# Entry layers of a twelve-layer attention kernel: keys written directly, folds through the value bank, loads on SyncE

### Which function is being tuned?

```python
x = x + attention(x, ctx; one head of 128)             # "first attention": ctx is 32 x 64, softmax over 32 tokens
for six layers:                                        # _L1, weights stacked
    tn = ln(x, g, b); x = x + mha(tn, tn, 16 heads of 64, mask) @ sa_ow + sa_ob     # self: softmax over 512 keys
    tn = ln(x, g, b); x = x + mha(ctx, tn, 16 heads of 64) @ ca_ow + ca_ob          # cross: 32 context tokens
    tn = ln(x, pg, pb); x = x + relu(tn @ w1 + b1) @ w2 + b2                        # feed-forward, 512 wide
x = layernorm(x + attention(x, ctx; softmax over the 512 queries), eps=1e-6) * gamma + beta   # "second attention"
for six layers: the same as above, other weights       # _L3
```

### What was edited?

- In the two entry layers the KA fills are written by ScalarE and VectorE straight into K, as KB is, and no DMA places them. The fills run in the order T0, the first KA, the four Q, the other KA, V, KB.
- The folds of the entry layers leave the tables. They are made in the bank PV, which holds the products with the values during the steps: FK and FT after the first attention, FM, FX and FN after the second, third and fourth KA; at layer 6, FK, FT and FM in steps 4 to 6 of the tail before, FX and FN within the second attention. The queries of the second tile take the places in steps 2 to 6.
- The projections of the context are split from the query product and made ahead of it. The first attention's weights are issued by ScalarE at the start; the masks are converted behind the layer norm.
- GpSimd finds the inverse deviations of four tiles in one pair of instructions in the entries. The second attention's layer norm uses two fused instructions for each tile.
- The weight loads of the later layers are issued by SyncE: during a layer, the feed-forward weights of that layer at step 1 and the next layer's weights at steps 2 and 7 (8 and 9 in an entry layer).
- Many places in the tables move by a few slots for all layers.

```diff
+LOADS = ((2, 7), (8, 9))
...
-            "T1": (430, 430, 240), "CS": (510, 510, 278), "CP": (1010, 840, 511), "CO": (1111, 930, 533),
...
+            "T1": (430, 430, 210), "CS": (520, 510, 278), "CP": (1010, 840, 510), "CO": (1111, 930, 535),
...
-            ("K", 2): 11, ("K", 3): 211, ("K", 4): 398, ("V", 0): 31, ("V", 1): 131, ("Q", 1, 0): 512,
-            ("Q", 1, 1): 898, ("Q", 1, 2): 691, ("Q", 1, 3): 1011, ("Q", 2, 0): 1111, ("Q", 2, 1): 1411,
-            ("Q", 2, 2): 1491, ("Q", 2, 3): 1633, ("Q", 3, 0): 1751, ("Q", 3, 1): 1910, ("Q", 3, 2): 2031,
-            ("Q", 3, 3): 2411,
+            ("K", 2): 94, ("K", 3): 211, ("K", 4): 338, ("V", 0): 94, ("V", 1): 131, ("Q", 2, 0): 1083,
+            ("Q", 2, 1): 1411, ("Q", 2, 2): 1491, ("Q", 2, 3): 1643, ("Q", 3, 0): 1751, ("Q", 3, 1): 1912,
+            ("Q", 3, 2): 2031, ("Q", 3, 3): 2410,
         },
         "entry": {
-            ("FK",): 232, ("FT",): 332, ("FM",): 432, ("FX",): 532, ("FN",): 632,
+            ("Q", 1, 0): 231, ("Q", 1, 1): 331, ("Q", 1, 2): 431, ("Q", 1, 3): 531,
         },
         "ahead": {
...
-            "RS": (325, 225, 140), "S1": (330, 300, 140), "M1": (337, 339, 140), "N1": (421, 421, 180),
...
+            "RS": (224, 223, 140), "S1": (330, 308, 142), "M1": (337, 339, 150), "N1": (418, 421, 180),
...
 def entry_fills(g):
 
     keys, values = ahead_fills(g)
-    return ([("T0", g, t) for t in range(QT)] + keys + values + [("Q", g, 0, i) for i in range(NQ)]
+    return ([("T0", g, t) for t in range(QT)] + keys[:1] + [("Q", g, 0, i) for i in range(NQ)] + keys[1:] + values
             + [("KB", g, i) for i in range(2)])
+
+
+FOLDED_IN_TAIL = {4: "FK", 5: "FT", 6: "FM"}
+FOLDED_AFTER = {("KA", 0, 1): "FM", ("KA", 0, 2): "FX", ("KA", 0, 3): "FN"}
 
...
         @block.sync
         def _(sp):
+            sp.dma_start(ctx_sb[:, :], ctx).then_inc(ld_ctx, 16)
             sp.dma_start(t_sb[:, :, :], x.rearrange("(q p) d -> p q d", p=128)).then_inc(ld_in, 16)
-            sp.dma_start(ctx_sb[:, :], ctx).then_inc(ld_in, 16)
-            sp.dma_start(w0_sb[:, :, :], w0).then_inc(ld_w0, 16)
-            sp.dma_start(w0kv_sb[:, :, :], w0kv).then_inc(ld_w0, 16)
-            sp.dma_start(cols0_sb[:, :], cols0).then_inc(ld_w0, 16)
-            sp.dma_start(rows0_sb[:, :, :], rows0.partition_broadcast(128)).then_inc(ld_w0, 16)
-            sp.dma_start(norm_sb[:, :, :], norms).then_inc(ld_w0, 16)
+            sp.dma_start(norm_sb[:, :, :], norms).then_inc(ld_norm, 16)
             sp.dma_start(first_sb[:, :, :], first.partition_broadcast(128)).then_inc(ld_first, 16)
+            sp.dma_start(ckv_sb[:, :, :], ckv[0]).then_inc(ld_c, 16)
+            sp.dma_start(cqo_sb[:, :, :, :], cqo[0]).then_inc(ld_c, 16)
+            sp.dma_start(wk_sb[:, :, :].rearrange("p n (h d) -> p (n h) d", h=2), wk[0][:, :, 0, :]).then_inc(ld_wk, 16)
+            sp.dma_start(wq_sb[:, 0, :, :], wq[0]).then_inc(ld_wq, 16)
+            sp.dma_start(wv_sb[:, :], wv[0]).then_inc(ld_wv, 16)
             sp.dma_start(cap[:, :, :].bitcast(I32), mask.rearrange("(q p) k -> p q k", p=128)).then_inc(ld_mask, 16)
             sp.dma_start(cm_sb[:, :], cmask.partition_broadcast(128)).then_inc(ld_mask, 16)
-            sp.dma_start(wk_sb[:, :, :].rearrange("p n (h d) -> p (n h) d", h=2), wk[0][:, :, 0, :]).then_inc(ld_wk, 16)
-            sp.dma_start(wv_sb[:, :], wv[0]).then_inc(ld_wv, 16)
-            sp.dma_start(ckv_sb[:, :, :], ckv[0]).then_inc(ld_c, 16)
-            sp.dma_start(cqo_sb[:, :, :, :], cqo[0]).then_inc(ld_c, 16)
-            sp.dma_start(wq_sb[:, 0, :, :], wq[0]).then_inc(ld_wq, 16)
...
                 for name in entry_fills(g):
-                    if name[0] == "KA":
-                        place_keys(name)
                     if name[0] == "Q":
                         place_queries(name)
+                if g:
+                    load_feedforward(g)
+
+            def load_feedforward(g):
+
+                wait_read(sp, ("FO", g - 1, QT - 1))
+                sp.dma_start(ffw_sb[:, :, :], ffw[g]).then_inc(ld_ff, 16)
+                sp.dma_start(cols_sb[:, :], cols[g]).then_inc(ld_ff, 16)
+                sp.wait_ge(bias_added[QT - 1], BIAS[("T0", g, QT - 1) if goes_on(g - 1) else ("T2", g - 1, QT - 1)])
+                sp.dma_start(rows_sb[:, :, :], rows[g].partition_broadcast(128)).then_inc(ld_rows, 16)
+
+            def load_folds_and_queries(g):
+
+                if g - 1 in ENTRIES:
+                    wait_folded(sp, g - 1)
+                else:
+                    wait_read(sp, ("FN", g - 1), ("FM", g - 1))
+                sp.dma_start(ckv_sb[:, :, :], ckv[g]).then_inc(ld_c, 16)
+                sp.dma_start(cqo_sb[:, :, :, :], cqo[g]).then_inc(ld_c, 16)
+                if g > 1:
+
+                    wait_read(sp, *[("Q", g - 2, QT - 1, i) for i in range(NQ)])
+                sp.dma_start(wq_sb[:, g % 2, :, :], wq[g]).then_inc(ld_wq, 16)
+
+            def load_rest(g):
+
+                wait_read(sp, ("KB", g - 1, len(KEYS["KB"]) - 1), ("V", g - 1, QT - 1, 1))
+                sp.dma_start(wk_sb[:, :, :].rearrange("p n (h d) -> p (n h) d", h=2), wk[g][:, :, 0, :]).then_inc(ld_wk, 16)
+                sp.dma_start(wv_sb[:, :], wv[g]).then_inc(ld_wv, 16)
+                if g > 1:
+
+                    sp.wait_ge(projected, 4 * NP * (g - 1) + 1)
+                sp.dma_start(wo_sb[:, g % 2, :, :], wo[g]).then_inc(ld_wo, 16)
 
             def step(g, s, n, own):
...
+            def norm_factors(last, eps):
+
+                e = ROOTED[last]
+                pool.wait_ge(ln_mv, AGGREGATED[last] + 1)
+                pool.sem_inc(pool_passed, 1)
+                pool.tensor_scalar(vpe[:, :], mv[:, :, 1], eps, None, ALU.add).then_inc(ln_vpe, QT)
+                pool.wait_ge(ln_vpe, e + 1)
+                pool.tensor_tensor(rstd[:, :], vpe[:, :], neghalf[:, :].to_broadcast([128, QT]), ALU.pow).then_inc(ln_rstd, QT)
+
             def entry(g):
                 if g == 0:
                     pool.wait_ge(ld_first, 16)
                 if g:
-                    for t in range(QT):
-                        norm_factor(("N2", g, t), EPS2)
-                for t in range(QT):
-                    norm_factor(("T0", g, t), EPS)
+                    norm_factors(("N2", g, QT - 1), EPS2)
+                norm_factors(("T0", g, QT - 1), EPS)
...
             def first_attention():
 
+                dve.wait_ge(ctx_products, 1)
+                stage1(dve.tensor_copy(ctxT[:, :], X[0][0:DK, 0:SK]))
                 dve.wait_ge(pe1, 1)
-                stage1(dve.tensor_copy(ctxT[:, :], X[0][0:DK, 0:SK]))
                 stage1(dve.tensor_copy(xT, TR[0][:, :]))
-                queries_keys_values(2, cols0_sb, ld_w0, 80, rows0_sb[0:SK, 0, :])
+                dve.wait_ge(ctx_products, 2)
+                dve.wait_ge(ld_biases, 32)
+                keys_values(X[0][:, 0:SK], X[1][0:SK, 0:D], cols0_sb, rows0_sb[0:SK, 0, :])
+                dve.wait_ge(pe1, 2)
...
+            def masks():
+
                 dve.wait_ge(ld_mask, 32)
                 dve.tensor_scalar(cap[:, :, :], cap[:, :, :].bitcast(I32), 0, MASKED, ALU.is_equal,
                                   ALU.mult).then_inc(cap_ready, 1)
...
             def second_attention(g):
                 base = n1
+                dve.wait_ge(ctx_products, 3)
+                dve.wait_ge(ld_w2, 64)
+                keys_values(PV[:, 0:SK], PV[0:SK, D:2 * D], cols2_sb, rows2_sb[0:SK, 0, :])
                 dve.wait_ge(pe1, 7)
                 stage1(dve.tensor_copy(xT, TR[0][:, :]))
-                queries_keys_values(8, cols2_sb, ld_w2, 64, rows2_sb[0:SK, 0, :])
+                dve.wait_ge(pe1, 8)
+                stage1(dve.tensor_scalar(qT1, SC[0][:, :], cols2_sb[:, 0:1], None, ALU.add))
 
                 dve.wait_ge(pe1, 9)
...
                 for t in range(QT):
-                    normalise(("N2", g, t))
-                dve.wait_ge(ln_xhat, NORMED[("N2", g, QT - 1)] + 1)
-                stage1(dve.tensor_tensor(xhat[:, :, :], xhat[:, :, :],
-                                         rows2_sb[:, 1:2, :].to_broadcast([128, QT, D]), ALU.mult))
-                dve.wait_ge(dve1, base + 9)
+                    dve.wait_ge(ln_mv, AGGREGATED[("N2", g, t)] + 1)
+                    dve.scalar_tensor_tensor(xhat[:, t, :], t_sb[:, t, :], mv[:, t, 0:1], rows2_sb[:, 1, :],
+                                             ALU.subtract, ALU.mult).then_inc(ln_xhat, 1)
                 for t in range(QT):
-                    dve.tensor_tensor(t_sb[:, t, :], xhat[:, t, :], rows2_sb[:, 2, :],
-                                      ALU.add).then_inc(res_ready[t], 1)
+                    dve.wait_ge(ln_rstd, ROOTED[("N2", g, t)] + 1)
+                    dve.wait_ge(ln_xhat, NORMED[("N2", g, t)] + 1)
+                    dve.scalar_tensor_tensor(t_sb[:, t, :], xhat[:, t, :], rstd[:, t:t + 1], rows2_sb[:, 2, :],
+                                             ALU.mult, ALU.add).then_inc(res_ready[t], 1)
 
```

(174 more changed lines are left out.)

91 lines of the change are left out of this document (29 added, 62 removed), and 42 rows, old and new, of the table AT.

### What did one profiled run look like?

The page is one execution under the profiler, slowest core; times in us unless marked ns, Lnnn a source line. Parts: engine busy times, 40 slices in busy tenths (PEclk is TensorE's granted clock), DMA queues, the critical chain, the costliest instruction groups (busy, mean ns, idle before and its releaser), DMA issues. The chain is left out here.

```text
span 1966.9 us, 43831 instructions; the slowest of 8 cores (1952.2 to 1966.9 us)
## 1 busy us (share of the span) xinstructions
PE 1760.9 (90%) x14573; PEld 1434.2 (73%) x14573; DVE 1220.3 (62%) x3344; ACT 1172.9 (60%) x2908; POOL 305.8 (16%) x666
## 2 busy tenths in 40 slices
PE   5889899899989989989975899899899989989986
PEld 3678678678768867867863688678678768768864
DVE  2557567567657656756743566567567567656754
ACT  1656566566666666656632666666566566666653
POOL 1012112201201211220111012112202201201210
PEclk9989999999999999999986999999999999999997
DMA  6263433424326244342303352443523425245220
GB/s 169 66 152 72 104 95 83 116 70 96 87 69 151 55 101 116 78 113 76 87 8 74 79 137 60 101 111 80 116 77 87 94 72 130 55 101 130 66 69 2
DMA packets 125994, 177.32 MB, mean 90 GB/s; under 512 B 43216, under 2 KB 70736, under 8 KB 123472
## 3 DMA queue, kind: packets, MB, share of 16 engines
q1 hardware_dynamic: 91104, 126.18, 27.4%
q10 hardware_dynamic: 34672, 48.34, 9.5%
HBM read 54.85 MB, written 0.07 MB: 28 GB/s over the span
## 5 line engine op out<-in xcount | busy, mean ns | idle before, releaser
L985 ACT ACTIVATE Ms<-Ms,nmax 128x512 f32<-128x512 f32 x720 | 514.5, 715 | 325.3 <-DVE nmax L884 320.5
L884 DVE CUSTOM_DVE_ANT_0 Ms<-SC,cap 128x512 f32<-128x512 f32 x720 | 468.1, 686 | 95.0 <-PE SC L1230 92.8
L1243 PE MATMUL TR<-ident,Ms 128*128 128x128 f32 x2880 | 378.6, 274 | 31.1 <-ACT PT L1039 28.5
L1243 PEld LDWEIGHTS TR<-ident,Ms 128*128 128x128 f32 x2880 | 328.5, 141 | 101.1 <-issue 78.1
L1229 PE MATMUL SC<-K,Z 128*128 128x512 f32 x720 | 331.0, 460 | 45.7 <-DMA Z<-Zw 24.2
L1268 PE MATMUL PV<-PT,V 128*64 128x128 f32 x5760 | 354.2, 276 | 0.0
L1268 PEld LDWEIGHTS PV<-PT,V 128*64 128x64 f32 x5760 | 310.7, 137 | 30.1 <-issue 30.1
L862 DVE COPY PT<-TR 128x512 f32<-128x512 f32 x360 | 245.0, 681 | 67.5 <-PE TR L1243 66.2
L1230 PE MATMUL SC<-K,Z 128*128 128x512 f32 x720 | 286.8, 398 | 0.0
L1039 ACT ACTIVATE PT<-TR 128x512 f32<-128x512 f32 x360 | 208.4, 579 | 38.5 <-issue 18.9
L610 POOL COPY rx<-rinv 128x256 f32<-128x256 f32 x180 | 71.6, 398 | 1020.5 <-DVE rinv L854 1020.5
(11 more groups left out here) (165 smaller groups left out, 2319.5 us busy)
## 6 DMA issues: line engine op xcount, KB each, us to landing
Z<-Zw SPq DMA_DIRECT2D x720, 128.0 KB, 2.4
K<-Kw SPq DMA_DIRECT2D x192, 128.0 KB, 2.4
cqo_sb<-cqo ACTq DMA_DIRECT2D x11, 1024.0 KB, 7.5
wk_sb<-wk ACTq DMA_DIRECT2D x11, 512.0 KB, 5.3
wv_sb<-wv ACTq DMA_DIRECT2D x11, 512.0 KB, 6.5
ckv_sb<-ckv ACTq DMA_DIRECT2D x11, 512.0 KB, 5.3
wq_sb<-wq ACTq DMA_DIRECT2D x11, 512.0 KB, 5.3
wo_sb<-wo ACTq DMA_DIRECT2D x11, 512.0 KB, 5.2
```

The costliest lines, as they stand in the source:

```text
L884: dve.tensor_tensor_reduce(Ms[:, n % 2, h, :], SC[h][:, :], cap[:, s // NP, :], -SCALE, 3.0e38, ALU.add, ALU.min, nmax[:, n % 2, h:h + 1]) ...
L985: act.activation(Ms[:, n % 2, h, :], Ms[:, n % 2, h, :], ACT.Exp, scale=-1.0, bias=nmax[:, n % 2, h:h + 1], accum_out=rsum[:, n // G % 2, ...
L1243: mm = pe.transpose(TR[h][:, c * 128:c * 128 + 128], Ms[:, m % 2, h, c * 128:c * 128 + 128], ident[:, :])
```

### What were the times without the change?

| | before |
|---|---|
| median of 3 executions | 1971.16 us (1968.42 to 2060.02) |
| profiled execution, its time | 1968.66 us |
| span of the profiled execution, slowest core | 1966.9 us |
| TensorE busy (matmul) | 1760.9 us, 90% |
| VectorE, ScalarE, GpSimd busy | 1220.3 (62%), 1172.9 (60%), 305.8 us (16%) |
| first scores of layer 0 begin at | 54.43 us |
| second attention begins (first transpose of the tokens) at | 1032.20 us |
| its chain: TensorE, then VectorE copies, wait for both projections | 3.29 us idle ahead of the query copy at 1037.32 |
| conversion of the masks on VectorE, between first attention and its layer norm | 1.22 us, at 26.03 |
| weight loads of the later layers | 11 of each, issued by ScalarE, 5.2 to 7.5 us from issue to landing |
| idle time of TensorE before the score transposes, all layers | 31.1 us, of it 28.5 released by ScalarE's copy of PT |

### What was predicted before the run?

TensorE was taken to set the pace in full layers, with the change acting mostly before the entry layers' first scores. Gains of 11, 12.5, 3 and 0 sum to 26 to 27 us: 1971 becomes 1944, 8 in 10 between 1928 and 1962.

### What happened to the run time?

The edit saved 5.0% of the run time.

The changed kernel takes 1868.87 us in its profiled execution (span 1867.1 us on the slowest core) against 1968.66 us (span 1966.9 us). The ratio of the times is 0.9495, with a 95% interval of 0.9473 to 0.9516: 5% faster, about 100 us. The plain median of its four executions is 1961.24 us, because in two of them one die of the chip ran at a lower clock (over 2,050 us); those are left out of every comparison here, on both sides.

What follows compares the result with a forecast made beforehand.

Steps and rivals of the forecast that it cites:

- New places for fills: 0: All layers: moving fills to other places in the tables gains 0 us, as TensorE has little idle time left.
- moving them into idle time: Entry layers' folds: FK and FT into idle time, 2 us (first entry); FX and FN, about 4 us (second).
- Issuing 66 loads from SyncE: Later layers' weight loads: issuing them from SyncE frees ScalarE, which released 28.5 us of TensorE's waits; 3 us taken.
- First entry, 11 us: Stretch before layer 0's first score: loads, keys, queries, masks, context products and folds, less about 2.5, gain 11 us.
- The wait for keys set by DMA: First entry: value fills waited 2.9 us for staged keys; writing keys directly was among terms of 4 + 2.5 + 2.5.
- the wait for placed queries: First entry: first scores waited 3.0 us for placed queries; earlier queries were among terms of 4 + 2.5 + 2.5.
- The 4 us for the loads: First entry: the query product waited 4.9 us for loads; putting loads on two queues gains 4 us.
- The masks' 1.2 us: First entry: taking the masks off the path before the first score gains 1.2 us.
- Second entry, 12.5 us: Stretch before layer 6's first score: context products, fused norm, keys, queries and folds, less 1 for longer copies, gain 12.5 us.
- The fused norm: Second entry's layer norm: dropping the 0.69 multiplication and some waits gains 2.5 us.
- The rival: Query placements behind weight loads in SyncE's queue hold TensorE 3 us in ten layers; with shifted fills, 1975 us; no chance stated.

### Why was the prediction wrong?

I forecast 1944 us, 26 to 27 us gained, and the kernel took 1869. The direction was right, and the size was off by nearly four times. The measured gain, 100 us on the slowest core and 96 on the median one, has three causes, each separated by a run. The largest is the rebuilding of the entry layers: alone it gave 44.7 us, of which 29.0 in the steps of those two layers and most of that from making the second token tile's queries two to five steps earlier (that exchange alone, in the old kernel, gave 24.6 us, 22.3 of them in those steps). New places for the fills gave 33.1 us on top, and taking the weight loads off ScalarE 18.0 us more.

**"New places for fills: 0, as TensorE has little idle time left to give."** This term failed most. TensorE was busy 261.72 of 280 us in full layers, and I read the missing 18 us as nothing. They were 6.5%, by my estimate some 110 us over the 1,700 us that the full layers take, in short waits behind ScalarE and VectorE. With the new places alone the old kernel became 17.7 us shorter in nine layers' steps and 11.9 in the tails; with the old places put back the changed kernel grew by 32 us. With the entries rebuilt, the new places took 6.2 us off TensorE's waits ahead of the first feed-forward product, 6.0 ahead of the transposes of normalised tokens, 4.1 ahead of the score transposes and 1.9 ahead of a cross-attention product.

**The steps of the two entry layers.** The sum stopped at the first score of each entry layer, but for the folds. Behind it the kernel held 135 us of own steps in which ordinary layers took 119: one subtraction between layers would have shown some 15 us twice, and a row that I had quoted has TensorE busy for only 54.31 of the first 65 us there, at a clock of 0.90. Half of it was one wait of 8.8 us: queries ready at 94.15 us were set in place only at 104.6, beside a 1 MB load, and the clock fell. In the old kernel, putting those loads eight steps later took 11 us off, and exchanging queries and folds, so that the queries come earlier, 24.6. In that last run the folds stayed within the steps and cost 2.9 us a layer, so moving them into idle time, which I counted as the gain of the steps, mattered most because it freed places for the queries.

**"Issuing 66 loads from SyncE frees ScalarE; I take 3."** The direction was right; the size was 18.0 us, and the path was another. I looked for the gain in the waits that ScalarE's copies ended ahead of the score transposes: those went only from 28.5 to 24.1 us in the whole change. I also counted 66 loads where ScalarE issued 99. Those that mattered most are the three in the last step of each of eleven tails, just ahead of the key copies that the next layer's first score needs. With the loads put back on ScalarE, TensorE waited 1.2 to 2.9 us ahead of those first scores instead of 1.1 to 1.2; at some of them the clock fell (0.79 over the next eight us). Of the 18.0 us, 8.2 lay in the tails, before those scores, and 6.1 in the nine ordinary layers' first steps behind them. Nor is a load always cheap to issue: of the pair of 512 KB loads for keys and values the second held ScalarE 1.36 to 3.23 us (median 1.60). Engine and step of the loads changed together, and their shares were not separated. The Trainium skill, "DMA: Bandwidth & Descriptors", section "Issuing engines are not separate DMA queues", says that starting DMAs from several engines saves only the issuing time, "which is usually small relative to the DMA itself". The trace agrees with the comparison (1.60 us to issue, 6.5 us to land), but the issuing time is what ScalarE lost here, and it was not small beside its 0.72 us exponentials.

**First entry, 11 us.** The stretch ahead of layer 0's first score gave 4. The wait for keys set by DMA (2.9 us) went as forecast, and the wait for placed queries (3.0 us) became one of 1.1 us for keys. The 4 us for the loads did not come: TensorE's query product began at 7.15 us instead of 10.20, but then VectorE waited for the row biases, the last of ScalarE's four loads (8.9 us from issue to landing), and an activation table load, which had run at 0.73 us under cover of the other loads, now stood on the path:

```profile
11.46 0.25 DVE L771 TENSOR_SCALAR PT<-X,cols_sb 128x32 f32<-128x32 f32 x1 [4.63 <-DMA Ms<-rows]
...
15.26 1.28 ACT L967 ACT_TABLE_LOAD   x1 [15.26 <-DVE XB L743]
```

TensorE's score product behind the biases starts at 12.61 us instead of 14.56, and the table load takes 1.3 of these 2 us back. The masks' 1.2 us did not come through either: VectorE begins the statistics of the layer norm 1.8 us earlier (25.42 instead of 27.25), but GpSimd now waits for those of all four tiles, and the first transposes of normalised tokens begin at 29.61 us instead of 29.67. The Trainium skill, "ScalarE: Activation LUTs", section "What ACT_TABLE_LOAD costs", gives about 1283 ns for the table load itself; the trace agrees (1.28 us).

**Second entry, 12.5 us** (the terms add up to 12.7). This was about right: from the last step of layer 5 to the first score of layer 6 the changed kernel takes 9.9 us less. The fused norm runs as two instructions a tile, and TensorE waits less for the product behind it:

```profile
1000.38 1.11 DVE L800 SCALAR_TENSOR_TENSOR xhat<-t,mv,Ms 128x128 f32<-128x128 f32 x4
...
1007.76 0.70 PE L1237 MATMUL X<-ident,xhat 128*128 128x128 f32 x2 [8.36 <-DVE xhat L710]
```

It waited 9.85 us there before. The entry layers rebuilt alone gave 9.1 of the 9.9 us. What each of the terms in the 12.5 gave was not tested.

**The rival** was that placements of queries would stand behind weight loads in SyncE's queue and make it 1975 us. A load for values did hold SyncE for 8.80 us in layer 0 (from 80.14 us), so the danger was real. It hit nothing, as the last placement of the second tile's queries had been issued by 76.62 us and the third tile's queries are made at step 10 or later. In ordinary layers the hold was about 1.5 us.

What stays open: which of the many moved places bring the 33 us. One was followed (the last key fill, 0.7 us of one step in each layer); the others were tested only together, and their gain in an ordinary layer sits in steps 6, 7, 11, 12 and 20. The clock fell behind some waits of 1.9 to 3.2 us ahead of a layer's first score and not behind others as long in the same run.

### What carries over to other kernels?

Compare equal units with each other before pricing a change: two layers with 135 us of own steps beside ordinary ones with 119 pointed to 32 us that no row of the page named. When TensorE is busy 93% of the time, the other 7% of a 2 ms kernel is still over 100 us, and where small copies stand in the order of ScalarE and VectorE decides it. Keep DMA issues off an engine whose next instruction the critical engine waits for, and make data that must be placed by DMA early enough to share the DMA engines with a weight load.

### What did the runs show of the hardware that was not expected?

The issue of a DMA can hold its engine many times longer than usual. On ScalarE a 512 KB load on its own (queries, output) took 0.33 to 0.37 us to issue, and the one for values right behind the one for keys 1.36 to 3.23 us. On SyncE the fifth of six loads in a row took 8.80 us (timeline of the changed kernel, layer 0); in the second entry layer it took 6.83, and in the other layers, where three stand in a row, 1.4 to 1.6:

```profile
79.50 0.60 SPq L564 DMA_DIRECT2D wk_sb<-wk  x1
80.14 8.80 SPq L565 DMA_DIRECT2D wv_sb<-wv  x1
88.99 0.43 SPq L569 DMA_DIRECT2D wo_sb<-wo  x1
```

Size and order alone do not explain it: on ScalarE a 1 MB load right behind a 512 KB one (the fold weights) took 0.61 to 0.67 us in nine layers of eleven. The cause stays open.

And a wait costs more than its length: behind the 8.8 us wait the granted clock was 0.84 over the next 13 us, and the same matmuls of the whole kernel took 31 us less in the changed kernel. The eleven starts of a layer behind the first one show the price of one fall. In the kernel before, TensorE waited 1.9 to 3.2 us ahead of them; at six the granted clock was 0.79 over the next 8 us and the first step took 3.6 to 4.0 us, at the other five it was 1.00 and the step took 2.3. In the changed kernel the waits are 1.1 to 1.2 us, the clock is 1.00 at all eleven, and every first step takes 2.3 us.
